# Two attention layers: order of the tokens, form of the position copies, and place of the bias fold

## The diff under test

The order of the tokens changes from (column block, row block, ...) to (half of the rows, column block, ...). rel_h is computed for two halves of the rows, so that one variant of h is 32 whole rows of its source. Tables have no copies by variant. `q_parts` and `q` have the half as an outer index, so each copy of q or w is made in two. For pair 0, two variants of h are copied ahead of w and two behind it, each variant with semaphores of its own. Copies for pair 1 come after those. h of the other pairs is one copy of a variant instead of two. The fold of the bias is done layer by layer.

```diff
@@ sync_layer @@
     def place_q(p, i):
-        sp.dma_start(t.q[i][0:W_HI, 0].bitcast(F32), t.q_parts[0:2 * QPART, p, :].bitcast(F32)).then_inc(S.rows[i], 16)
-        sp.dma_start(t.q[i][Q_LAST:MAIN, 0].bitcast(F32), t.q_parts[2 * QPART:QROWS, p, :].bitcast(F32)).then_inc(S.rows[i], 16)
+        for n in range(NHALF):
+            sp.dma_start(t.q[i][0:W_HI, 0, n].bitcast(F32), t.q_parts[0:2 * QPART, n, p, :].bitcast(F32)).then_inc(S.rows[i], 16)
+            sp.dma_start(t.q[i][Q_LAST:MAIN, 0, n].bitcast(F32), t.q_parts[2 * QPART:QROWS, n, p, :].bitcast(F32)).then_inc(S.rows[i], 16)
     def place_h(p, i):
         for v in range(VARIANTS):
-            for part in range(2):
-                source = scratch["h"][part, :, p - 1].rearrange("(r v e) n -> v r e n", v=VARIANTS, e=2)[v]
-                sp.dma_start(t.q[i][MAIN + KROWS * part:MAIN + KROWS * (part + 1), v].bitcast(F32), source).then_inc(S.h_rows[i][v], 16)
-
-    def place_w(p, i):
-        sp.dma_start(t.q[i][W_HI:W_LO, 0].bitcast(F32), t.w_parts[0][:, p].bitcast(F32)).then_inc(S.rows[i], 16)
-        if p < 2:
-            sp.wait_ge(S.rel_lo, REL_UNITS)
-        sp.dma_start(t.q[i][W_LO:Q_LAST, 0].bitcast(F32), t.w_parts[1][:, p].bitcast(F32)).then_inc(S.rows[i], 16)
-    for p in range(2):
-        sp.wait_ge(S.qk_lo, p + 1)
-        sp.wait_ge(S.q_again, p + 1)
-        place_q(p, p)
-    sp.wait_ge(G.k_fixed, 4)
+            source = scratch["h"][:, p - 1, QPART * v:QPART * (v + 1)].rearrange("k (r m) n -> k r (m n)", r=KROWS)
+            sp.dma_start(t.q[i][MAIN:128, v].rearrange("r h e n -> r (h e n)").bitcast(F32), source).then_inc(S.h_rows[i][v], 16)
+
+    def place_w(p, i, part):
+        first = (W_HI, W_LO)[part]
+        for n in range(NHALF):
+            sp.dma_start(t.q[i][first:first + SIDE, 0, n].rearrange("r e (g n) -> r (e g) n", g=COLBLOCKS).bitcast(F32),
+                         t.w_parts[part][:, n, p].bitcast(F32)).then_inc(S.rows[i], 16)
+
+    sp.wait_ge(S.qk_lo, 1)
+    sp.wait_ge(S.q_again, 1)
+    place_q(0, 0)
+    sp.wait_ge(G.k_fixed, 4 * NHALF)
     sp.wait_ge(S.qk_lo, Q_SPLITS + 1)
     place_k(0, 0)
-    place_k(1, 1)
-    sp.wait_ge(S.rel_hi, TABLE_UNITS)
-    place_first_h(sp, t, S, 0)
-    sp.wait_ge(S.rel_lo, TABLE_UNITS)
-    place_first_h(sp, t, S, 1)
-    sp.wait_ge(S.rel_hi, REL_UNITS)
-    place_w(0, 0)
-    sp.wait_ge(S.rows[0], 16 * rows_loads(0))
-    place_w(1, 1)
-    sp.wait_ge(S.h_first, 16 * 8)
-    sp.wait_ge(S.h_stored, 64)
+    for v in range(2):
+        sp.wait_ge(S.rel_hi, TABLE_UNITS)
+        place_first_h(sp, t, S, v, 0)
+        sp.wait_ge(S.rel_lo, TABLE_UNITS)
+        place_first_h(sp, t, S, v, 1)
+    sp.wait_ge(S.rel_hi, REL_UNITS)
+    place_w(0, 0, 0)
+    sp.wait_ge(S.rel_lo, REL_UNITS)
+    place_w(0, 0, 1)
+    for v in range(2, VARIANTS):
+        for part in range(2):
+            place_first_h(sp, t, S, v, part)
+    for part in range(2):
+        place_w(1, 1, part)
+    sp.wait_ge(S.q_again, 2)
+    place_q(1, 1)
+    place_k(1, 1)
+    for v in range(VARIANTS):
+        sp.wait_ge(S.h_rows[0][v], 16 * h_loads(0))
+    sp.wait_ge(S.h_stored, 16 * 2)
     place_h(1, 1)
@@ place_first_h: 4 copies of 64 lines of 1 KB a part -> one copy of 32 lines of 2 KB for each variant and part @@
+    eng.dma_start(t.q[0][MAIN + KROWS * part:MAIN + KROWS * (part + 1), v].rearrange("r h e n -> r (h e n)").bitcast(F32),
+                  t.h_parts[part][QPART * v:QPART * (v + 1), 0].bitcast(F32)).then_inc(S.h_rows[0][v], 16)
@@ store_layer @@
-        for b in range(2):
-            dst = scratch["h"][part].rearrange("k u (g b n) -> k (u g) b n", g=COLBLOCKS, b=2)[:, :, b]
-            src = t.h_parts[part][b::2, 1:PAIRS].rearrange("p u (g n) -> p (u g) n", g=COLBLOCKS)
-            pool.dma_start(dst, src.bitcast(F32)).then_inc(S.h_stored, 16)
+        dst = scratch["h"][part].rearrange("u k n -> k u n")
+        pool.dma_start(dst, t.h_parts[part][:, 1:PAIRS].bitcast(F32)).then_inc(S.h_stored, 16)
@@ tensor_layer @@
-                    queries = grid[:, :, b, :, first, :, i]
+                    queries = grid[:, :, :, b, :, first, :, i].rearrange("p h u a i -> p (h u) a i")
-                    queries = grid[:, :, :, HBLOCKS // 2 * b + first, :, i, :].rearrange("p u g b l -> p (u g) b l")
+                    queries = grid[:, b, :, :, first, :, i, :].rearrange("p u g b l -> p (u g) b l")
-        if p == 0:
-            pe.wait_ge(S.h_first, 16 * 8)
-        else:
-            pe.wait_ge(S.h_rows[p % 2][0], 16 * h_loads(p))
+        pe.wait_ge(S.h_rows[p % 2][0], 16 * h_loads(p))
@@ fold_products, fold_bias: called once in each layer, for that layer @@
-def fold_products(nc, pe, t, G):
+def fold_products(nc, pe, t, G, layer):
-    for layer in range(LAYERS):
-        for oc in range(NC2):
+    for oc in range(NC2):
```

More of the change, by code:

```diff
@@ L40 @@
 WBLOCKS = KCOLS // BLOCK
-GRID = N // COLBLOCKS
 QPART = 2 * HD
@@ L63 @@
 LINE = PAIRS * SIDE
[L64 to L70, removed]
+TABLE = SPAN * 2
+W_COLUMNS = 4 * SPAN + 4
+KEY_TILES = [4 * (v // 2) + 2 * g + v % 2 for v in range(VARIANTS) for g in range(COLBLOCKS)]
 SHIFT = 24.0
@@ L88, in rows_loads @@
 def rows_loads(p):
-    return 4 * (p // 2 + 1)
+    return 8 * (p // 2 + 1)
 def keys_loads(p):
@@ L98, in h_loads @@
 def h_loads(p):
-    return 2 * ((p + 1) // 2)
+    return p // 2 + (1 if p % 2 else 2)
 def output_rows(p, n):
@@ L190, in __init__ @@
         self.keys = [sem(f"keys{i}") for i in range(2)]
-        self.h_first = sem("h_first")
         self.h_rows = [[sem(f"h_rows{i}{v}") for v in range(VARIANTS)] for i in range(2)]
@@ L261, in __init__ @@
         self.lora_b = sb("lora_b", [2 * (N // 128), 3, C])
-        self.table_rows = sb("table_rows", [QROWS, TABLE])
+        self.table_rows = sb("table_rows", [QROWS, 2, TABLE])
         self.averages = sb("averages", [CH, 2, CH])
         self.ident = sb("ident", [128, 128])
-        self.tables = sb("tables", [QROWS, 1 + 2 * TABLE], F32R)
+        self.tables = sb("tables", [QROWS, W_COLUMNS + 4 * SPAN], F32R)
         self.eps = sb("eps", [CH, 1])
@@ L273, in __init__ @@
         self.rstd = sb("rstd", [CH, NC2])
-        self.q_parts = sb("q_parts", [QROWS, PAIRS, N], F32R)
-        self.q = [sb(f"q{i}", [128, VARIANTS, 2, N], F32R) for i in range(2)]
+        self.q_parts = sb("q_parts", [QROWS, NHALF, PAIRS, BANK], F32R)
+        self.q = [sb(f"q{i}", [128, VARIANTS, NHALF, 2, BANK], F32R) for i in range(2)]
         self.k = [sb(f"k{i}", [128, 2, N], F32R) for i in range(2)]
@@ L300, in __init__ @@
         self.centred = self.probs[0][0:CH]
-        self.x_hi, self.x_lo = (self.q[0][0:CH, VARIANTS - NC2 + part] for part in range(2))
-        self.h_parts = [self.q[1][:, 1:VARIANTS].rearrange("p v e n -> p (v e n)")[:, GRID * PAIRS * part:GRID * PAIRS * (part + 1)]
+        self.x_hi, self.x_lo = (self.q[0][0:CH, VARIANTS - NC2 + part].rearrange("p h e n -> p (h e n)").rearrange("p (c n) -> p c n", c=NC2)
+                               for part in range(2))
+        self.h_parts = [self.q[1][:, 1:VARIANTS].rearrange("p v h e n -> p (v h e n)")[:, BANK * PAIRS * part:BANK * PAIRS * (part + 1)]
                         .rearrange("p (u n) -> p u n", u=PAIRS) for part in range(2)]
@@ L305, in __init__ @@
                                 for part in range(2))
-        self.w_parts = [self.split[:, QUADS * part:QUADS * (part + 1), :].rearrange("p u (g n) -> p (u g) n", g=2)
-                        for part in range(2)]
+        self.w_parts = [self.split[:, QUADS * part:QUADS * (part + 1), :].rearrange("p u n -> p (u n)")
+                        .rearrange("p (h u n) -> p h u n", h=NHALF, u=PAIRS) for part in range(2)]
         self.k_hi = [self.late[QPART * 2:128, 0], self.late[:, 1]]
@@ L399, in round_tables @@
     eng.wait_ge(G.gaps_set, 1)
-    eng.tensor_copy(own_tables(t), t.table_rows[:]).then_inc(W.table_hi, 1)
+    for is_w in range(2):
+        eng.tensor_copy(own_table(t, is_w, slice(0, QROWS)), table_source(t, is_w, slice(0, QROWS))).then_inc(W.table_hi, 1)
 def split_tables(eng, t, W):
[L405 to L408, removed]
@@ L411, in own_tables, with own_table @@
-def own_tables(t):
-    return t.tables[:, 1:].rearrange("p (n b) -> p n b", b=2)[:, :, 0]
+    eng.wait_ge(W.table_hi, 2)
+    rows = slice(QPART, 2 * QPART)
+    for is_w in range(2):
+        low = own_table(t, is_w, rows)
+        eng.tensor_tensor(low, table_source(t, is_w, rows), low.bitcast(F32), ALU.subtract).then_inc(W.table_set, 1)
+    eng.wait_ge(W.table_set, 2)
+def own_table(t, is_w, rows):
+    if is_w:
+        return t.tables[rows, W_COLUMNS:W_COLUMNS + 4 * SPAN].rearrange("p (n b) -> p n b", b=2)[:, :, 0]
+    return t.tables[rows, 2:2 + 4 * SPAN].rearrange("p (n s) -> p n s", s=4)[:, :, 0:2]
@@ L416, in table_window, with table_source, place_first_h @@
+def table_source(t, is_w, rows):
+    own = t.table_rows[rows, is_w, :]
+    return own if is_w else own.rearrange("p (n e) -> p n e", e=2)
```

(93 more changed lines are left out.)

## The program it belongs to

```python
def layer(x, ...):            # x: (8, 32, 32, 192), 12 heads of 16, two such layers, the second with rank-4 adapters on q, k, v
    n = h * w                                                    # 1024 tokens
    qkv = x.reshape(b, n, dim) @ qkv_w + qkv_b
    q, k, v = ...                                                # (b * 12, n, 16)
    attn = jnp.einsum('bqc,bkc->bqk', q * SCALE, k)
    rel_h = jnp.einsum('bhwc,hkc->bhwk', r_q, Rh)                # Rh, Rw: tables indexed by query row/column - key row/column
    rel_w = jnp.einsum('bhwc,wkc->bhwk', r_q, Rw)
    attn = attn + rel_h[:, :, :, :, None] + rel_w[:, :, :, None, :]
    out = softmax(attn) @ v
    return out @ proj_w + proj_b
x = x + layer0(group_norm(x)); x = x + layer1(group_norm(x))
```

## Where the time went without the edit

| | |
|---|---|
| median of 3 runs | 327.38 us |
| the profiled execution | 327.77 us, span of its slowest core 326.0 us |
| cores | spans 321.2 to 326.0 us, granted clock 0.909 to 0.919 |
| TensorE (PE) busy | 306.0 us, 94% |
| ScalarE (ACT) busy | 233.5 us, 72% |
| VectorE (DVE) busy | 158.6 us, 49% |
| GpSimd (POOL) busy | 40.6 us, 12% |
| scores, line 609 | 384 matmuls, 117.5 us |
| values, line 620 | 768 matmuls, 103.6 us |
| exp, line 774 | 192 instructions, 185.9 us |
| DMA | 14267 packets, 31.10 MB; 3320 packets under 512 B, 5176 under 2 KB |

### Profiler output for the unedited kernel

The page is one execution under the profiler, slowest core; times in us unless marked ns, Lnnn a source line. Parts: engine busy times, 40 slices in busy tenths (PEclk is TensorE's granted clock), DMA queues, the critical chain, the costliest instruction groups (busy, mean ns, idle before and its releaser), DMA issues.

```text
span 326.0 us, 4274 instructions; the slowest of 8 cores (321.2 to 326.0 us)
## 1 busy us (share of the span) xinstructions
PE 306.0 (94%) x1621; PEld 162.6 (50%) x1621; DVE 158.6 (49%) x262; ACT 233.5 (72%) x269; POOL 40.6 (12%) x46
## 2 busy tenths in 40 slices
PE   8899999999999999999989898599999999999990
PEld 8669986343433443333347898333443433344330
DVE  2886734413393445451477964440624444644052
ACT  1366644899689999999427754379999998999920
POOL 6653103031030000000003410300000000000000
PEclk9969755999999999999999955599999999999997
DMA  6326686597293959610000678564959595950003
GB/s 175 81 54 102 171 141 105 184 168 137 50 131 65 141 84 130 85 15 0 2 1 15 104 200 144 87 195 76 124 91 131 83 131 77 142 88 0 2 0 105
DMA packets 14267, 31.10 MB, mean 95 GB/s; under 512 B 3320, under 2 KB 5176, under 8 KB 14240
## 3 DMA queue, kind: packets, MB, share of 16 engines
q1 hardware_dynamic: 12416, 24.68, 48.9%
q0 software_dynamic: 1712, 6.01, 5.8%
q10 hardware_dynamic: 112, 0.07, 0.1%
HBM read 7.94 MB, written 6.03 MB: 43 GB/s over the span
## 4 chain that ended last, share of the span: by engine, by line
PE 85%; DVE 7%; DMA 3%; ACT 2%; issue 1%; SPq 1%; DVEq 0%; ACTq 0%
PE scores L609 34%; PE acc L620 29%; PE scores L597 5%; PE scores L555 5%; PE acc L565 3%; DMA q<-split 3%; PE scores L521 2%; PE acc L597 2%; PE scores L636 2%; DVE q L866 2%; ACT probs_ring L774 1%; PE acc L1020 1%; DVE x L976 1%; PE acc L346 1%; DVE q L855 1%
## 5 line engine op out<-in xcount | busy, mean ns | idle before, releaser
L774 ACT ACTIVATE probs_ring<-scores 128x1024 f32<-128x1024 f32 x192 | 185.9, 1022 | 31.9 <-PE scores L609 31.9
L609 PE MATMUL scores<-q,k 128*128 128x512 f32 x384 | 117.5, 430 | 5.6 <-DMA q<-split 5.1
L609 PEld LDWEIGHTS scores<-q,k 128*128 128x128 f32 x384 | 66.8, 193 | 93.3 <-issue 40.6
L620 PE MATMUL acc<-probs_ring,v 128*32 128x512 f32 x768 | 103.6, 611 | 1.3 <-ACT probs_ring L774 1.3
L894 DVE CAST q<-q 112x2048 fp32r<-112x2048 f32 x36 | 43.9, 1275 | 36.5 <-DMA q<-split 13.8
L899 DVE STREAM_TRANSPOSE turned<-acc 128x512 f32<-128x512 f32 x12 | 8.6, 716 | 88.7 <-PE acc L620 88.7
L620 PEld LDWEIGHTS acc<-probs_ring,v 128*32 128x32 f32 x768 | 15.2, 108 | 37.8 <-issue 32.3
L555 PE MATMUL scores<-q,split 96*128 96x512 f32 x72 | 22.2, 461 | 1.9 <-DVE q L866 0.8
L499 POOL CAST q_parts<-q_parts 32x1024 fp32r<-32x1024 f32 x12 | 12.4, 1033 | 91.5 <-ACT q_parts L736 90.7
L597 PE MATMUL scores<-q_parts,tables 96*128 96x192 f32 x96 | 20.0, 379 | 0.9 <-issue 0.9
L597 PEld LDWEIGHTS scores<-q_parts,tables 96*128 96x128 f32 x96 | 19.2, 279 | 1.0 <-issue 1.0
(11 more groups left out here) (84 smaller groups left out, 155.3 us busy)
## 6 DMA issues: line engine op xcount, KB each, us to landing
q<-split SPq DMA_DIRECT2D x24, 256.0 KB, 5.5
scratch_h<-q POOLq DMA_DIRECT2D x8, 640.0 KB, 6.8
q<-scratch_h SPq DMA_DIRECT2D x80, 64.0 KB
k<-late SPq DMA_DIRECT2D x36, 128.0 KB, 7.8
q<-q_parts SPq DMA_DIRECT2D x12, 256.0 KB, 7.0
q<-q_parts SPq DMA_DIRECT2D x12, 128.0 KB, 7.4
q<-q SPq DMA_DIRECT2D x16, 64.0 KB
x<-in_x SPq DMA_DIRECT2D x4, 192.0 KB, 5.0
```

Source lines behind the costliest of these rows:

```text
L609: product = nc.tensor.matmul(dst[:, half(n)], t.k[p % 2][:, e, bass.ts(KEY_TILES[s], 128)], t.q[p % 2][:, KEY_TILES[s] % VARIANTS, e, half ...
L620: last = nc.tensor.matmul(t.acc[p % 2][VW * m:VW * (m + 1), :], t.v[:, p, KEY_TILES[s], HD * e:HD * e + VW], probs[:, e, half(n)], start=( ...
L774: nc.scalar.activation(t.probs[n % P_RING][:, e, :], score_buffer(t, m)[:], ACT.Exp, bias=-SHIFT).then_inc(S.exp_done, 1)
```

## A guess before measuring

TensorE repeats a fixed step in the score loop, unchanged; the gain lies in the stretch ahead of it, once per layer. Gains of 2.1 and 1.8 us sum to 3.9, less 0.3 for the clock: 323.8 us, range 321.8 to 326.6.

## Measured

The edit cost 1.0% of the run time.

The kernel got slower: 330.73 us median (330.24 to 331.41, 4 runs) against 327.44 us (327.11 to 327.79, 4 runs), a ratio of 1.0101 with a 95% interval of 1.0074 to 1.0129. The profiled execution took 330.24 us, with a span of 328.2 us on its slowest core, core 5, which was the slowest before too. Its cores lie at 326.5 to 328.2 us (before: 321.2 to 326.0), so core 5 understates the difference: its span grew by 2.2 us.

The account below looks back on a forecast made before the run.

Parts of the forecast that it names:

- The start of the second layer: Ahead of the second score loop: w lands near 205.2, fold ends about 205.1, scores start near 205.6, gaining about 2.1 us.
- The start of the first layer: Ahead of the first score loop: fold ends near 49.7, w lands near 50, a gain of about 1.8 us.
- TensorE's low granted clock: First steps of the score loops: the low clock may last longer when they begin sooner; 0.3 us taken off the gain.
- The step that failed: Later pairs in the score loops: 15 issues before and after, expected to stay hidden behind about 17 us of steps.
- The rival of the prediction: Doubled w and q copies and the store make w land 9 us after issue, pair 1's rows late: about 329 us; slower 0.09.

## Review

### Why the prediction was right at the start of the scores and wrong in the loop

The forecast was 323.8 us, 3.6 us faster; the kernel was 3.3 us slower, 330.73 us, above the range of 321.8 to 326.6.

**The main cause.** h is the part of the position bias that goes by key row; each pair of heads fetches it in four pieces, the variants. Each variant of a later pair became one 128 KB copy whose DRAM source begins with a dimension of 2, high and low part. Such a copy was carried by two of the sixteen DMA engines: its semaphore recorded 2 landings, one for each engine, where the old copies got 8, and the DMA share between the bursts was 0.13 to 0.15. The two engines then had 512 KB of h a pair beside their share of q, w and k. They were still at the h of one pair, until 116.2 us, when the rows of the next were queued behind it, so fourteen engines delivered rows by 112.1 us and two by 118.5 us. The first h copy of that next pair, issued at 110.7 us, landed at 122.0 us, and the scores that waited for it began at 122.2 us. A pair came to take up to 18.6 us instead of 16.96, and the score loops lost 2.9 and 3.7 us on the profiled core. With h laid out in DRAM so that the same copy is sixteen equal lines the kernel took 323.26 us; with 8 KB of padding that kept the two parts from merging, 331.16 us. That is 7.9 us for the number of engines alone.

The Trainium skill, page "DMA: Bandwidth & Descriptors", section "Why a DMA increments its semaphore by 16 and not by 1", gives the rule: the engines of a copy are the largest number up to 16 that divides the slowest dimension of both its sides. By that rule the h copies have 2, and the trace agrees, with 2 landings for the changed kernel's leading dimension of 2, 8 with h in two copies of eight lines, and 16 with sixteen equal lines.

**The start of the second layer** was to be released by w, the column part of the bias, near 205.2, and by the fold of the v bias near 205.1, with scores at 205.6. The profiled core reached this stage 0.9 us late; with that taken off, w landed at 204.5 and the fold and the scores stood at 205.5. The gain was 2.24 us, forecast 2.1. The size is right, but two small misses offset each other in it: the last w copy landed 4.0 us after its issue and not 5, and the fold came 0.4 us later than forecast and alone set the start, since the products of the position bias in front of it took 13.6 us where they had taken 13.1. The forecast also said that before the change w could not be issued until the last of these products was rounded at 198.33; that rounding ended at 198.10, and the last of the eight h issues at 198.28. That h copies ahead of w hold it is borne out: with all eight put ahead again, in the kernel whose h is fetched in sixteen equal lines, the time rose from 323.26 to 328.75 us. Of the delay of w in the second layer about half came from the longer row of issues, which put its own issue off, and half from a longer landing.

**The start of the first layer** was forecast 1.8 us sooner and came 2.00 us sooner, with a fold of 1.70 us that ended at 49.88 (forecast 49.7). w landed at 48.9, forecast 50. Right, and here too the fold set the start.

**TensorE's low granted clock** was given 0.3 us. Where no h copy is late, the loops took 107.10 and 103.63 us (sixteen equal lines) or 107.45 and 103.89 us (two copies of eight), against 106.84 and 103.84 before: 0.05 to 0.66 us more in all. The term has about the right size and does not matter here; that the clock is what these differences come from is not shown.

**The step that failed** was the statement that each later pair has 15 issues before and after, "with larger h lines but smaller q and w lines", hidden behind 17 us of steps. It weighed the copies by number and line size. The number of issues was right, and the extra q and w copies are harmless: with all eight of them a pair, and h in two copies of eight lines, the kernel took 323.28 us. But the same 512 KB on two engines instead of eight outlasted the pair. The diff showed it: the source `k r (m n)` begins with two parts, and in `scratch` these lie the h of all five pairs apart, too far to merge into sixteen rows. The time without this fault, 323.3 us, is within 0.6 us of the forecast.

**The rival of the prediction** named rows that arrive late, but by the doubled q and w copies and the store, at pair 1 alone. Its time of 329 us is near the measured one by luck: w landed 4.0 us after its last issue, not 9, and the rows were late at the later pairs, by the h copies.

### What to carry to other kernels

Fewer, longer copies are not cheaper if their leading dimension shrinks: count the landings that a copy's semaphore gets, or look for a DMA share near 2/16 that lasts between bursts. Give a copy a longer leading dimension, by the layout in DRAM if need be (8 and 16 both gave 323.3 us here), and see whether neighbouring dimensions merge, since padding of 8 KB alone decided between 323.3 and 331.2 us. A copy on few engines also delays later copies that use all sixteen, because each of those has a piece on the same engines: of 128 pieces of a pair's rows 112 had landed by 112.1 us, the last 16 by 118.5 us.

### What the runs showed of the hardware that was not expected

- A copy on two engines moves at the pace of these two: the records show its 8 KB packets at 0.31 us each when only two engines work (26 GB/s an engine, 41 to 57 GB/s in all), and at 0.75 to 0.98 us each while all sixteen work. In the kernel before, 4 KB packets took about 0.51 us with sixteen engines at work, 131 GB/s in all. So a backlog on two engines hardly shrinks during the bursts of the others.
- Written dimensions can merge before the copy is issued: a source written as 2 by 8 rows got sixteen landings where the distance between the parts was that of eight rows, and two where 8 KB of padding lay between them.
- Sixteen engines were no faster to the end than eight for h: 323.26 and 323.28 us. The 128 KB of a variant landed 1.2 us apart on sixteen engines, 1.75 us apart on eight, and 5.6 and 4.8 us apart on two that also had rows to carry.
- An issue of a 64 KB copy on SyncE took 0.7 to 0.9 us in the mean in groups of four (2.87 and 3.65 us) and 0.9 to 1.2 us in groups of eight (6.98 and 9.58 us), with single ones of up to 2.2 us. What sets that was not tried.
